# Self-attention's centring and the context norms' scale and shift folded into weights made on the chip, with a new issue order

### What does this kernel compute?

```python
def _ln(x, g, b):
    mu = jnp.mean(x, axis=-1, keepdims=True)
    var = jnp.mean(jnp.square(x - mu), axis=-1, keepdims=True)
    return (x - mu) * jax.lax.rsqrt(var + EPS) * g + b
...
# layer 0 (_mha multiplies q, k, v by wq.T, wk.T, wv.T, attends, and the result by wo.T)
q = _ln(q, g_sa, b_sa)
q = q + _mha(q, q, q, sa_wq, sa_wk, sa_wv, sa_wo)
q = _ln(q, g_qca, b_qca)
k = _ln(k, g_kca, b_kca)
v = _ln(v, g_vca, b_vca)
q = q[..., :D] + _mha(q, k, v, ca_wq, ca_wk, ca_wv, ca_wo)
h = _ln(q, g_out, b_out)
h = jax.nn.relu(h @ ffn_w1.T + ffn_b1) @ ffn_w2.T + ffn_b2
return q + h
...
# layer 1
x = x + _mha(x, x, sa_wq, sa_wk, sa_wv, sa_wo)
x = x + _swiglu(x, samlp_wg, samlp_wu, samlp_wd)
x = x + _mha(x, y, ca_wq, ca_wk, ca_wv, ca_wo)
x = x + _swiglu(x, camlp_wg, camlp_wu, camlp_wd)
```

### What does the change do?

The scale and shift of the two context norms are no longer applied to the context (two GpSimd passes for each batch, into k_in and v_in). VectorE multiplies the key and value weights of the cross attention by the scales once, a pair of one-column matmuls makes the shifts, and the shifts are added as biases where the projection and the turned heads are copied out of PSUM. The centring of the norm behind the self-attention goes into a centred output weight; a matmul of the centring matrix with normed_in is accumulated into the same bank, and the separate addition and its tile are gone. With them all five ORDER strings are replaced. The new strings hold the same steps of threads A, E, W, D, L, Y and Z, and C and G without those that were dropped and with the weight step.

```diff
@@ -135,7 +134,7 @@
                 ("stack", kind, b), ("v", "self", b)])
     if kind == "pc":
         return (norm_steps("ctx0", b) + norm_steps("ctx1", b)
-                + [("load", "c", b + 1), ("affine", "ctx", b), ("proj", kind, b), ("split", kind, b), ("stack", kind, b), ("v", "cross", b)])
+                + [("load", "c", b + 1)] + ([("weights", 0)] if b == 0 else []) + [("proj", kind, b), ("split", kind, b), ("stack", kind, b), ("v", "cross", b)])
     if kind == "qs":
         return (attended_steps("self", b) + norm_steps("mid", b)
                 + [("affine", "mid", b), ("proj", kind, b), ("split", kind, b), ("stack", kind, b)])
@@ -190,31 +189,31 @@
 
 ORDER = {
     "SP": (
-        "CZYDLGCGDDGGDDCDCCCCCCCLLZLY"
+        "CCDDGGGGCDDCDDCCCLLCCLLCYYZZ"
     ),
     "POOL": (
-        "CGCGCDAGDAAADGADDAACADAAAAAACACAAACAACAAAAAACAACACCAAAAAACCACAACACAAACAAAAAA"
+        "CDGGAAAAAACADAAACADAAAAAAAAAAAAACCAAAAAAAACAAACAAAAAAAAAAAAA"
     ),
     "ACT": (
-        "ECEEEEEEWEELEEWLCYLYCLCLLCYLCLLZYYZYZLZZZLYZZZLYYZLZLYLLYZLZZYZZLLZYYYYZYZYY"
...
+        "CCCCDDDDGGGGGGGGGGGGEEEEEEWEEEEWEEEEWEEEEWCCCCEDDDDEEEWEEEEWEEEEWEEWCCCCDDDDEEEEEEEEEEWEEEEEEEEWEEEE"
+        "EEEEWEEEEEEEEWEEECCCCCEWEEEEWEEEEWEEEEWECCCCECCCCCCEELLLLLLLLLLLLLLLLLLLEEEEWEEEEEEEEWEEEEEEEEWEEEEE"
+        "EEEWECCCCCECCCCCCELLLLLLLLLLLLLLLLLLLEWEEEEWEEEEWEEEEWCCCCEEEEEEEEWEEEEEEEEWEEEEEEEEWEEEEEEEEWCCCCCE"
+        "EEEEEEEWEEEEEEEEWEEEEEEEEWEEEEEEWCCCCCYYYYYYYYYYYYYYYYYYYZZZZZZZZZZZZZZZZZZZ"
     ),
     "DVE": (
-        "AACAAAAAACACALAALAALAALALCLCLCLLYCCYLYYLCLLLZZZLZLLZYZLZZZLLLZYLZYYZYYYYZZZZZYLYYLYYZLLZYZLYZYZLYYZY"
...
+        "CCCDDDGGGGGGGAAAAAAAAAAAAAAAAAAAAAAAAAAAAAAAAAACCCCCADDDAAAAAAAAAAAAAAAAAAACCCCCADDDAAAAAAAAAAAAAAAA"
+        "AAAAAAAAAAAAAAAAAAAAAAAAAAAAAAACCCCCAAAAAAAAAAAAAAAAAACCCCCACCCAAALLLLLLLLLLLLLLLLLLLLLLLAAAAAAAAAAA"
+        "AAAAAAAAAAAAAAAAAAAAAAAACCCCCAACCCALLLLLLLLLLLLLLLLLLLLLLLAAAAAAAAAAAAAAAAACCCCCAAAAAAAAAAAAAAAAAAAA"
+        "AAAAAAAAAAAAAAAAAAAACCCCCAAAAAAAAAAAAAAAAAAAAACCCCCYYYYYYYYYYYYYYYYYYYYYYYZZZZZZZZZZZZZZZZZZZZZZZ"
     ),
     "PE": (
-        "CCGGCDGGCGDGDGGAAGAGADAADAAAGAAEEDAEEAAWEEAADAEAEAEEWEAEEEWEEGWAACDAACDAACDACAACEEAADAEEACAAEAWAEAEA"
-        "EEWAAEEAEAEAAEEAWAEAAAWAACDAACEAEACEAEACEEAAWAEEACAAEAEWAEAECAEEAAWAEEAAAAWAAEEAAEAEEAEAWAEAEAEAEAEA"
...
-        "CLCYCYYCLCLYLCLLCLYLYCLZZLZYZYLLZLZLZYZZZYZLYZZZLZZYZYLYYYLLYZLYZZLZZLLYZYLZYYZYZYLYYZLYZYZY"
+        "CCCCDDDDGGGGGGGGGGGGGAAAAAAAAAAAEAAEAEAEAEAWAEAEAEAEAWAEAEAEAEAWAEAEAEAEAWAEACCCCCCEADDDDEAEAWAEAEAE"
+        "AEAWAEAEAEAEAWAEAEAEAAWAACCCCCCADDDDAEAAEAEAEAEAWAEAEAEAEAWAEAEAEAEAWAEAEAEAEAWAEAEAEAEAWAEAEAEAEAWA"
+        "EAEAEAEAWAEAEAEAEAWAEAEAEAEAWCCCCCCCCAEAEAEAEAWAEAEAEAEAWAEAEAEAEAWAEAEACCCCCCEACCCCCCEAWAEALLLLLLLL"
+        "LLLLLLLLLLLLLLLLLLLLLEAEAEAWAEAEAEAEAWAEAEAEAEAWAEAEAEAEAWAEAEAEAEAWAEAEAEAEAWAEAEAEAEAWAEAECCCCCCCC"
+        "AEACCCCCCEAWLLLLLLLLLLLLLLLLLLLLLLLLLLLLLAEAEAEAEAWAEAEAEAEAWAEAEAEAEAWAEACCCCCCEAEAEAWAEAEAEAEAWAEA"
+        "EAEAEAWAEAEAEAEAWAEAEAEAEAWAEAEAEAEAWAEAEAEAEAWAEAEAEAEAWAEACCCCCCCCEAEAEAWAEAEAEAEAWAEAEAEAEAWAEAEA"
+        "EAEAWAEAEEEWAEEEEWEEEEWEEEWCCCCCCCCYYYYYYYYYYYYYYYYYYYYYYYYYYYYYZZZZZZZZZZZZZZZZZZZZZZZZZZZZZ"
     ),
 }
@@ -568,20 +572,7 @@
                 pool.wait_ge(part_made[c], 2 * n + 1)
                 nc.gpsimd.tensor_tensor(out[:, 2, :], rest[c][:, cols], out[:, 1, :], ALU.subtract).then_inc(part_made[c], 1)

-            def affine_ctx(n, b):
-                if n != "ctx":
-                    return
-                c = chain_of("ctx", b)
-                pool.wait_ge(scaled[c], LN_NO["ctx1", b] + 1)
-                if b == 0:
-                    pool.wait_ge(const_loaded, 16)
-                else:
-                    pool.wait_ge(v_made[chain_of("ctx", b - 1)], V_NO["cross", b - 1] + 1)
-                for name, out in (("k", k_in), ("v", v_in)):
-                    nc.gpsimd.tensor_scalar(out[:, :], unit[c][:, :], vec(f"g_{name}"), vec(f"b_{name}"),
-                                            ALU.mult, ALU.add).then_inc(ctx_affine[c], 1)
-
-            run("POOL", dict(neg=neg_split, split=split, affine=affine_ctx))
+            run("POOL", dict(neg=neg_split, split=split))

         @block.scalar
         def _(act):
@@ -608,7 +599,13 @@

                     act.wait_ge(stacked[kind], 16 * stacked_by(kind, b - 1))
                 act.wait_ge(proj_made[c], n + 1)
-                nc.scalar.copy(part[kind][:, 0, :], ps[:, bank(kind, b), 0:cols]).then_inc(first_made[c], 1)
+                if kind == "pc":
+                    if b == 0:
+                        act.wait_ge(shift_kept, 1)
+                    nc.scalar.activation(part[kind][:, 0, :], ps[:, bank(kind, b), :], ACT.Identity, bias=ctx_shift[:, 0:1])\
+                        .then_inc(first_made[c], 1)
+                else:
+                    nc.scalar.copy(part[kind][:, 0, :], ps[:, bank(kind, b), 0:cols]).then_inc(first_made[c], 1)

             def v(u, b):
                 c = chain_of(u, b)
@@ -642,7 +639,12 @@

             def back(u, b):
                 act.wait_ge(back_made, SEG[u, b] + 1)
-                nc.scalar.copy(heads_f[:, :], ps[:, bank("qs" if u == "self" else "f", b), 0:TQ]).then_inc(heads_done, 1)
+                if u == "self":
+                    nc.scalar.copy(heads_f[:, :], ps[:, bank("qs", b), 0:TQ]).then_inc(heads_done, 1)
+                else:
+
+                    nc.scalar.activation(heads_f[:, :], ps[:, bank("f", b), 0:TQ], ACT.Identity, bias=ctx_shift[:, 1:2])\
+                        .then_inc(heads_done, 1)

             def up(m, b):
                 act.wait_ge(ffn_made, 2 * b + m + 1)
@@ -715,20 +717,31 @@
             dve.wait_ge(keep_set, 1)
             nc.vector.tensor_scalar(keep[:, :], neg_rows[:, :], 1.0, None, ALU.add).then_inc(keep_set, 1)

-            def pair_up():
+            def prepare():

                 dve.wait_ge(w_rest_loaded, 16)
                 nc.vector.tensor_copy(wq_pair[:, :].rearrange("p (e d s) -> p e d s", e=2, d=DH0),
                                       w("cross_wq").rearrange("p (s e d) -> p e d s", e=2, d=DH0)).then_inc(wq_paired, 1)
+                nc.vector.tensor_reduce(wo_sum[:, 0:1], w("self_wo"), AX, ALU.add, negate=True).then_inc(wo_set, 1)
+                dve.wait_ge(wo_set, 1)
+                nc.vector.tensor_scalar(wo_sum[:, 1:2], wo_sum[:, 0:1], 1.0 / D, None, ALU.mult).then_inc(wo_set, 1)
+                dve.wait_ge(wo_set, 2)
+                nc.vector.tensor_scalar(wo_centred[:, :], w("self_wo"), wo_sum[:, 1:2], None, ALU.add).then_inc(wo_set, 1)

             def ln_unit(n, b):
                 i, c, at = LN_NO[n, b], chain_of(n, b), ln_at(n)
                 dve.wait_ge(rooted[c], 3 * i + 3)
                 nc.vector.tensor_tensor(unit[c][:, at], ps[:, bank(n, b), 0:TQ], rstd[c][:, at], ALU.mult).then_inc(scaled[c], 1)

+            def ctx_weights(_):
+                dve.wait_ge(w_second_loaded, 16)
+                for i, name in enumerate("kv"):
+                    nc.vector.tensor_scalar(w_ctx[:, i, :], w(f"cross_w{name}"), vec(f"g_{name}"), None, ALU.mult)\
+                        .then_inc(ctx_scaled, 1)
+                dve.wait_ge(shift_made, 1)
+                nc.vector.tensor_copy(ctx_shift[:, :], ps[:, bank("pc", 0), 0:2]).then_inc(shift_kept, 1)
+
             def ln_affine(n, b):
-                if n == "ctx":
-                    return
                 c = chain_of(n, b)
                 out = normed_out[:, :] if n == "out" else normed["in"][:, b, :] if n == "in" else normed["mid"][:, b % 2, :]
                 dve.wait_ge(scaled[c], LN_NO[n, b] + 1)
@@ -741,8 +754,12 @@

                     dve.wait_ge(part_made[c], 2 * n)
                 dve.wait_ge(first_made[c], n + 1)
-                nc.vector.tensor_tensor(rest[c][:, cols], ps[:, bank(kind, b), cols], part[kind][:, 0, :], ALU.subtract)\
-                    .then_inc(less_made[c], 1)
+                if kind == "pc":
+                    nc.vector.scalar_tensor_tensor(rest[c][:, :], ps[:, bank(kind, b), :], ctx_shift[:, 0:1],
+                                                   part[kind][:, 0, :], ALU.add, ALU.subtract).then_inc(less_made[c], 1)
+                else:
+                    nc.vector.tensor_tensor(rest[c][:, cols], ps[:, bank(kind, b), cols], part[kind][:, 0, :], ALU.subtract)\
+                        .then_inc(less_made[c], 1)

             def place(n):

@@ -785,11 +802,13 @@
                     .then_inc(divided, 1)

             def wo(u, b):
-                before = normed["in"][:, b, :] if u == "self" else normed["mid"][:, b % 2, :]
-                dve.wait_ge(projected, SEG[u, b] + 1)
-                nc.vector.tensor_tensor(attended[u][:, :], ps[:, bank("qs" if u == "self" else "f", b), 0:TQ], before, ALU.add).then_inc(residual, 1)
                 if (u, b) == ("self", 0):
-                    pair_up()
+                    prepare()
+                if u == "self":
```

(83 more changed lines are left out.)

### What does the profiler show before the change?

One profiled execution on the slowest core, in us unless ns is written; L12 is line 12 of the kernel. 1 busy time (PEld: TensorE's weight loads), 2 busy tenths in 40 slices (PEclk: granted clock), 3 DMA queues, 4 the chain that ended last, 5 costly groups with the idle time before them and its releaser, 6 DMA issues.

```text
span 349.2 us, 6662 instructions
## 1 busy us (share of the span) xinstructions
PE 326.8 (94%) x2464; PEld 190.5 (55%) x2464; DVE 239.7 (69%) x448; ACT 226.3 (65%) x489; POOL 74.3 (21%) x235
## 2 busy tenths in 40 slices
PE   4788999989889999999999999999999999999996
PEld 2553445435334555546565753365556776765785
DVE  7127648987997768888956779876833645576544
ACT  3333473754757766778777658567964775966980
POOL 9234232341232111343212223211100000000000
PEclk9856799999999999999999999899999999999999
DMA  5469414303010000103000301000010000000001
GB/s 175 119 205 296 102 46 111 79 14 90 15 32 9 0 2 2 47 32 91 2 2 0 100 2 47 0 2 2 0 47 3 0 1 0 2 0 2 0 2 45
DMA packets 17455, 15.05 MB, mean 43 GB/s; under 512 B 1936, under 2 KB 16144, under 8 KB 17296
## 3 DMA queue, kind: packets, MB, share of 16 engines
q1 hardware_dynamic: 17424, 14.63, 15.2%
HBM read 5.97 MB, written 0.52 MB: 19 GB/s over the span
## 4 chain that ended last, share of the span: by engine, by line
PE 78%; DVE 12%; ACT 5%; issue 4%; DMA 1%; POOL 0%; SPq 0%; ACTq 0%; POOLq 0%
PE ps L981 13%; PE ps L942 7%; DVE neg_max L775 7%; PE ps L965 6%; PE ps L1008 4%; PE ps L1159 4%; PE ps L1168 4%; PE ps L1151 4%; PE ps L886 3%; PE ps L891 3%; PE ps L1122 3%; PE ps L1134 3%; PE ps L1103 3%; PE ps L961 2%; PE ps L1032 2%
## 5 line engine op out<-in xcount | busy, mean ns | idle before, releaser
L775 DVE TENSOR_REDUCE neg_max<-ps 128x1 f32<-128x512 f32 (+1 forms) x192 | 125.3, 686 | 29.4 <-PE ps L965 16.3
L639 ACT ACTIVATE probs_t<-ps 128x512 f32<-128x512 f32 x192 | 107.0, 598 | 40.1 <-PE ps L942 39.1
L965 PE MATMUL ps<-k_stack_cross,q_stack_cross 64*128 64x512 bf16 x128 | 41.6, 386 | 2.1 <-DVE neg_max L775 1.9
L555 POOL TENSOR_TENSOR neg_part<-neg_max,zeros 128x4 bf16<-128x4 f32 (+1 forms) x48 | 10.7, 223 | 149.9 <-DVE neg_max L775 149.7
L942 PE MATMUL ps<-q_stack_cross,k_stack_cross 64*128 64x256 bf16 x256 | 38.6, 275 | 0.8 <-DVE neg_max L775 0.3
L981 PE MATMUL ps<-probs_t,v_ones_cross 128*32 128x256 f32 x512 | 34.9, 393 | 0.2 <-ACT probs_t L639 0.2
L965 PEld LDWEIGHTS ps<-k_stack_cross,q_stack_cross 64*128 64x128 bf16 x128 | 11.2, 93 | 23.0 <-DVE neg_max L775 14.9
L961 PE MATMUL ps<-k_stack_self,q_stack_self 64*128 64x256 bf16 x128 | 22.3, 289 | 1.4 <-DVE neg_max L775 0.5
L942 PEld LDWEIGHTS ps<-q_stack_cross,k_stack_cross 64*128 64x128 bf16 x256 | 13.7, 94 | 15.7 <-DVE q_stack_cross L758 4.1
L942 PE MATMUL ps<-q_stack_self,k_stack_self 64*128 64x256 bf16 x128 | 20.3, 279 | 1.0 <-DVE q_stack_self L758 0.8
L981 PEld LDWEIGHTS ps<-probs_t,v_ones_cross 128*32 128x32 f32 x512 | 13.9, 110 | 13.4 <-issue 6.3
(11 more groups left out here) (183 smaller groups left out, 589.4 us busy)
## 6 DMA issues: line engine op xcount, KB each, us to landing
k_stack_cross<-part_pc SPq DMA_DIRECT2D x24, 128.0 KB, 2.4
weights<-w_all SPq DMA_DIRECT2D x1, 2048.0 KB, 9.8
q_stack_self<-part_ps SPq DMA_DIRECT2D x24, 64.0 KB, 2.0
k_stack_self<-part_ps SPq DMA_DIRECT2D x24, 64.0 KB, 2.0
q_stack_cross<-part_qs SPq DMA_DIRECT2D x24, 64.0 KB, 2.0
c_in<-ctx_t SPq DMA_DIRECT2D x4, 256.0 KB, 3.9
ctx<-ctx_t SPq DMA_DIRECT2D x4, 256.0 KB, 3.7
weights<-w_all SPq DMA_DIRECT2D x1, 704.0 KB, 4.7
```

The source lines that it names most:

```text
L639: nc.scalar.activation(probs_t[:, n // UNIT % 3, n % UNIT, :, :], ps[:, 2 + n % 2, :].rearrange("p (t q) -> p t q", t=2), ACT.Exp, scale=D ...
L775: nc.vector.tensor_reduce(out, src, AX, ALU.max, negate=True).then_inc(ring_done, 1)
L965: last = mm(ps[:, i % 2, :], q_stack[u][half(h), b % 2, h // 2, p * P:(p + 1) * P], k_stack[u][half(h), b % 2, h // 2, :], start=True, sto ...
```

### How fast was the old version?

| | |
|---|---|
| time, median of 3 runs (lowest, highest) | 352.23 us (347.61, 352.26) |
| the profiled execution, time and span | 350.96 us, 349.2 us |
| mean granted TensorE clock | 0.966 |
| TensorE matmul (PE) busy | 94% |
| TensorE weight load (PEld) busy | 55% |
| VectorE (DVE) busy | 69% |
| ScalarE (ACT) busy | 65% |
| GpSimd (POOL) busy | 21% |
| chain that ended last | PE 78%, DVE 12%, ACT 5%, issue 4% |

### Did it help?

Run time went up by 87.6%.

The changed kernel takes 654.87 us (median of 4 runs, 652.65 to 662.0) where the kernel before takes 349.92 us: a ratio of 1.876, 95% interval 1.852 to 1.899. Single executions of one kernel can come out some per cent slower than its others; a ratio with an interval leaves the slow ones out, the medians beside it include them. The profiled execution has a span of 653.3 us and a mean granted TensorE clock of 0.772 (before 0.966).

A forecast was written before the change was run, and what follows sets the result against it. The prediction took TensorE to bound the kernel, busy 326.8 of 349.2 us. It summed 352 + 68 + 70 + 30 + 20 = 540, less 4 us saved and 11 already idle: about 525 us, range 465 to 585.

The forecast's parts named there:

- Unbroken blocks make TensorE wait out each dependency: In the new in-order queues, each block makes TensorE wait: 68 us in layer 1, about 70 in other blocks, 30 in the ring.
- the ring of layer 0's score matmuls: Layer 0's score ring, left to itself, waits on the maxima and the exponentials: about 30 us of idle time.
- the other blocks' term: Norm, turn and feed-forward blocks of C, D and G, now unbroken, the start among them: about 70 us of idle time.
- the credit for idle time before: Taken off the sum: 11 of the 22 us that TensorE is idle already in the kernel before.
- A block of layer 1 lasts 45 us: Each batch of layer 1: 28 us of TensorE work, 45 us of latency, so 17 us idle, four times, 68 us.
- Slower matmuls add 10 to 30 us: More stretches where TensorE pauses and its granted clock drops, as at 0.77 in the first 35 us; 20 in the sum.
- The folded weights save 2 to 5 us: Dropped GpSimd context passes and VectorE additions, against small weight preparations: 2 to 5 us saved on the path, mostly at the start.

### Why the prediction had the direction right and the size wrong

The main cause of the measured outcome is the new issue order, not the folded weights. With the new arithmetic and the old order the kernel took 353.61 us (1.020 times the kernel before, 1.011 to 1.029); with the old arithmetic and the new order it took 661.88 us. The loss has two halves: TensorE stands idle 159 us more, and it is busy 145 us longer for the same work. At least 80 us of the second half come from a lower granted clock in the blocks where TensorE pauses.

Step by step:

- *Unbroken blocks make TensorE wait out each dependency.* Right, and rightly sized in the sum. The forecast was 68 us of idle time in layer 1's blocks, 70 us more in the blocks of norms, turns and feed-forward, 30 us in the ring of layer 0's score matmuls, less 11 us that were idle already: 157 us. The traces show 22.4 us idle before and 181.7 after, 159.3 more: 71.4 us in the layer-1 blocks, 83.5 in the others (start included), 26.9 in the ring. That the sum fits so closely is in part luck: the other blocks' term was 13.5 us too low and the credit for idle time before was 11.4 us too low, and the two nearly cancel. Taking the last two batches in turn instead of one behind the other, and nothing else, shortened their 110.0 us to 70.6.
- *A block of layer 1 lasts 45 us.* That is about what it lasts at full clock: 47.2 us in the runs whose pauses were filled with useless matmuls. As changed it lasted 53.3 to 56.2 us.
- *Slower matmuls add 10 to 30 us*, 20 in the sum. This is the step that failed. TensorE's busy time grew from 326.8 to 471.6 us, by 145 us for the same work, and the 125 us that the term lacks are nearly all of the 130 by which the forecast of 525 us fell short. In the layer-1 blocks the granted clock was 0.72 to 0.77, in the later blocks of turns, norms and feed-forward 0.50 to 0.64, means over times at its two levels of 1.2 and 2.4 GHz; a feed-forward block ran almost wholly at the lower one (0.52) though no pause of TensorE inside it was over 1.92 us. Filling the pauses with matmuls that nobody reads, with the order and the work's own waits as they were, made the kernel 80 us faster (574.66 us) at a mean clock of 0.937 instead of 0.772, and the busy time of the work alone fell by 90 us, to 381.7. This shows that the low clock came with the pauses, and that it cost at least 80 us on the path. The other 55 us over the kernel before were not separated; part of them is still the clock, which stayed at 0.55 in the first half of a feed-forward block in that run.
- The estimate had the evidence in hand. The start of the kernel before, with 25 of 35 us busy, ran at 0.77. The forecast itself put TensorE idle for 17 of 45 us in each of four layer-1 blocks, a larger share than in that start, and then charged the slow clock with 20 us for the whole kernel. Two batches of layer 1 are 54.2 to 54.7 us of TensorE work at or near full clock (with the two alternating, and with the pauses filled) and were 72.5 us as changed: about 36 us for four batches, before the other blocks are counted at all.
- *The folded weights save 2 to 5 us.* Missed, too: under the old order the kernel with them was 1 to 3% slower (353.61 against 348.87 us). Where, no run here tells.

The Trainium skill, on the page "TensorE: Matmul & The Clock Gate", section "What's actually happening", says that "the default state is throttled, and activity releases the throttle". This case agrees in the last two blocks, where filled pauses brought the clock from 0.75 and 0.77 to 1.00 with every dependency as it was.

### What carries over to other kernels?

When a change makes the engine that was 94% busy wait, price the wait and then price the same work again at the clock that such stretches show: here the two terms were of like size, 159 us of waiting and 145 us of longer busy time. In this kernel, where each engine takes its steps in the order given, the interleaving of independent threads is what kept the critical engine dense; a change of arithmetic that comes with a new issue order should be timed under the old order first, as here the order was 301 of the 305 us. Two independent batches taken in turn were enough to cover most of the waits (110.0 to 70.6 us) and to hold the clock at 0.95.

### What did the runs show of the hardware?

Useless matmuls made a kernel faster: 638.87 us with 146 of them in the last two blocks and 574.66 us with 898 throughout, against 654.87 us without. The clock was 0.52 in a feed-forward block in which TensorE was busy for 14.93 of 21.20 us and never paused for more than 1.92 us. Recorded busy time alone does not tell the clock either: with filler in such a block TensorE was busy for 9.05 of 9.40 us at 0.55, while filler in the layer-1 blocks brought the clock to 1.00. What makes the difference stays open.

The granted clock cannot be trusted at the start. The view by stretches gives 1.00 for the first 56.9 us of the changed kernel, yet a pair of float32 matmuls in it took 1.22 us, as long as at 0.52 later; the same pair took 0.70 us in the run with filler throughout:

```profile
45.50 1.22 PE L912 MATMUL ps<-b_probs_t,constants 128*128 128x256 f32 x2 [0.47 <-ACT b_probs_t L586]
```

The page "TensorE: Matmul & The Clock Gate" of the Trainium skill warns in its section "Seeing it yourself" that clock events in traces have been observed to be unreliable; the duration of a known matmul is the better reading. The start of the kernel before has the same fault: its first 9 us read 1.00, yet a pair in them took 1.22 us. So the means that take in the start, 0.77 for the first 35 us before and 0.772 for the changed kernel, read too high.
